# Attention block with rotary embedding, eight cores: v of two head pairs made with tokens on partitions, in products of 256 columns

## The edit

- v of pairs 0 and 1, 2 and 3, 4 and 5 is made together (`v_product`): a tile of 128 tokens of x is the stationary operand, and 256 weight columns, 128 of each pair, stream past it. 36 such matmuls (two token tiles) make one job. The transposes and `raw_v` are gone.
- The bias of v is added where the rows of the attention are split for the output projection.
- In the loop, pairs 1 and 3 ("heavy") carry the k of the next pair and the v of the next two pairs; pairs 0, 2 and 4 ("light") carry q and k of the next pair and q of the one after. v of pairs 0 and 1 is made before the loop, q of pair 1 in the loop.
- The splits of weights, the rope and the order of loads on the queue are placed anew; q has two raw buffers; the ring of exponentials holds 8 tiles and not 12; `acc_sum` shares the first half of `acc`.
- The low part of the last attention rows (first half) is taken on VectorE and not on GpSimd.

```diff
-X_PLAN = {
-    0: [("q", 0, 11)], 1: [("q", 0, 2)], 2: [("q", 0, 2)], 3: [("q", 0, 3)], 4: [("tr", 0, 1)],
-    6: [("q", 1, 5)], 7: [("q", 1, 2)], 8: [("q", 1, 11)], 9: [("k", 0, 2)], 10: [("k", 0, 9)],
-    11: [("k", 0, 4)], 12: [("k", 0, 3)], 13: [("k", 1, 3)], 14: [("k", 1, 7)], 16: [("k", 1, 8)],
-    17: [("v", 0, 2)], 20: [("v", 0, 9)], 21: [("v", 0, 7)], 24: [("v", 1, 13)], 25: [("v", 1, 2)],
-    26: [("v", 1, 3)], 29: [("tr", 1, 0)],
+LIGHT_X_PLAN = {
+    0: [("q", 1, 0, 11)], 1: [("q", 1, 0, 2)], 2: [("q", 1, 0, 2)], 3: [("q", 1, 0, 3)],
+    6: [("q", 1, 1, 5)], 7: [("q", 1, 1, 2)], 8: [("q", 1, 1, 11)], 9: [("k", 1, 0, 2)],
+    10: [("k", 1, 0, 9)], 11: [("k", 1, 0, 4)], 12: [("k", 1, 0, 3)], 13: [("k", 1, 1, 3)], 14: [("k", 1, 1, 7)],
+    16: [("k", 1, 1, 8)], 17: [("q", 2, 0, 2)], 20: [("q", 2, 0, 9)], 21: [("q", 2, 0, 7)],
+    24: [("q", 2, 1, 13)], 25: [("q", 2, 1, 2)], 26: [("q", 2, 1, 3)],
 }
 
-FIRST_X_PLAN = {
-    0: [("k", 0, 9)], 1: [("k", 0, 3)], 2: [("k", 0, 1)], 3: [("k", 0, 5)], 4: [("tr", 0, 1)], 6: [("k", 1, 6)],
-    8: [("k", 1, 12)], 9: [("v", 0, 2)], 10: [("v", 0, 2)], 12: [("v", 0, 4)], 13: [("v", 0, 2)],
-    16: [("v", 0, 8)], 18: [("v", 1, 1)], 19: [("v", 1, 4)], 20: [("v", 1, 1)], 21: [("v", 1, 3)],
-    22: [("v", 1, 3)], 24: [("v", 1, 6)], 29: [("tr", 1, 0)],
+HEAVY_X_PLAN = {
+    0: [("k", 1, 0, 11)], 1: [("k", 1, 0, 3)], 2: [("k", 1, 0, 4)], 3: [("k", 1, 1, 3)], 4: [("k", 1, 1, 5)],
+    5: [("k", 1, 1, 5)], 6: [("k", 1, 1, 5)],
+    10: [("v", 1, 0, 12)], 11: [("v", 1, 0, 8)], 12: [("v", 1, 0, 6)], 13: [("v", 1, 0, 10)],
+    15: [("v", 1, 1, 10)], 16: [("v", 1, 1, 16)], 17: [("v", 1, 1, 4)], 18: [("v", 1, 1, 6)],
+    20: [("v", 1, 2, 14)], 21: [("v", 1, 2, 12)], 22: [("v", 1, 2, 6)], 23: [("v", 1, 2, 4)],
+    25: [("v", 1, 3, 8)], 26: [("v", 1, 3, 8)], 27: [("v", 1, 3, 8)], 28: [("v", 1, 3, 6)], 29: [("v", 1, 3, 6)],
 }
 
-LAST_X_PLAN = {0: [("tr", 0, 1)]}
+
+def is_heavy(pair):
+
+    return pair % 2 == 1 and pair < LAST
 
 
 def x_plan(pair):
-    return LAST_X_PLAN if pair == LAST else X_PLAN if pair else FIRST_X_PLAN
-
-
-def transposes(pair):
-
-    return {i: (pair + j[1], j[2]) for i, jobs in x_plan(pair).items() for j in jobs if j[0] == "tr"}
+    plan = {} if pair == LAST else HEAVY_X_PLAN if is_heavy(pair) else LIGHT_X_PLAN
+    left = {i: [j for j in jobs if pair + j[1] < PAIRS] for i, jobs in plan.items()}
+    return {i: jobs for i, jobs in left.items() if jobs}
...
+    return {max(i for i, jobs in x_plan(pair).items() for j in jobs if j[:3] == job): (job[0], pair + job[1], job[2])
+            for job in {j[:3] for jobs in x_plan(pair).values() for j in jobs}}
+
+
+
+SPLIT_W = {
+    0: {10: ("q", 2), 19: ("k", 2), 28: ("v", 2)}, 1: {7: ("v", 3), 30: ("q", 3)},
+    2: {4: ("k", 3), 10: ("q", 4), 19: ("k", 4), 28: ("v", 4)}, 3: {7: ("v", 5), 30: ("q", 5)}, 4: {4: ("k", 5)}, 5: {},
+}
+LIGHT_ROPE = {7: [("q", 0)], 8: [("q", 1)], 14: [("k", 0), ("k", 1)]}
+HEAVY_ROPE = {5: [("q", 0)], 7: [("q", 1)], 12: [("k", 0), ("k", 1)]}
+LIGHT_ROPE_ADD = {10: [("q", 0)], 11: [("q", 1)], 19: [("k", 0), ("k", 1)]}
+HEAVY_ROPE_ADD = {7: [("q", 0)], 9: [("q", 1)], 14: [("k", 0)], 15: [("k", 1)]}
+HEAVY_ROUND, HEAVY_LOW = {12: "q", 17: "k"}, {13: "q", 18: "k"}
...
-W_BUF = {"q": 0, "k": 1, "v": 0}
-
-POOL_SETUP, DVE_SETUP = 8, 6
-
-RING = 12
+START_W = 3
+
+
+def w_buf(o, e):
+    return {"q": 0, "k": 1, "v": e % 2}[o]
+
+
+def last_use(o, e):
+
+    return (o, e - e % 2, 3) if o == "v" else (o, e, 1)
+
+
+def w_before(o, e):
+
+    return max((j for j in W_ORDER[:W_AT[o, e]] if w_buf(*j) == w_buf(o, e) and j not in (("v", 0), ("v", 1))),
+               key=lambda j: W_AT[j])
+
+
+V_JOBS, V_HEADS, V_SLOTS = 4, 4, 5
+
+
+def v_base(e):
+    return 1 if e // 2 == 1 else 0
+
+
+def v_slot(e, h):
+
+    if e == 1:
+        return 1 - h
+    return v_base(e) + 2 * (e % 2) + h if e > 1 else 2 + h
...
-RING = 12
+START_W = 3
+
+
+def w_buf(o, e):
+    return {"q": 0, "k": 1, "v": e % 2}[o]
+
+
+def last_use(o, e):
+
+    return (o, e - e % 2, 3) if o == "v" else (o, e, 1)
+
+
+def w_before(o, e):
+
+    return max((j for j in W_ORDER[:W_AT[o, e]] if w_buf(*j) == w_buf(o, e) and j not in (("v", 0), ("v", 1))),
+               key=lambda j: W_AT[j])
+
+
+V_JOBS, V_HEADS, V_SLOTS = 4, 4, 5
+
+
+def v_base(e):
+    return 1 if e // 2 == 1 else 0
+
+
+def v_slot(e, h):
+
+    if e == 1:
+        return 1 - h
+    return v_base(e) + 2 * (e % 2) + h if e > 1 else 2 + h
+
+
+POOL_SETUP, DVE_SETUP = 8, 5
+
+RING = KT
...
-        vs = [sb(f"vs{h}", [P, KT, 3 * D], f32r) for h in range(2)]
+        vs = sb("vs", [P, V_SLOTS, KT, 3 * D], f32r)
         p_hi, p_lo = sb("p_hi", [P, RING, Q], f32r), sb("p_lo", [P, KT // 2, Q], f32r)
-        acc, acc_sum, sum_hi = sb("acc", [P, 2, Q]), sb("acc_sum", [P, Q]), sb("sum_hi", [P, Q], f32r)
+        acc, sum_hi = sb("acc", [P, 2, Q]), sb("sum_hi", [P, Q], f32r)
         sum_lo = sb("sum_lo", [P, Q], f32r)
+        acc_sum = acc[:, 0]
...
+        def w_pairs(e, low):
+
+            both = p_flat[:, 2 * low * C:2 * low * C + 2 * C] if e < 2 else (w_lo if low else w_hi)[:]
+            return both.rearrange("p (b c) -> p b c", b=2)
+
+        def v_part(e, j, low):
+
+            at = v_base(e)
+            return vs[:, at:at + V_HEADS, 2 * j:2 * j + 2, (1 - low) * D:(2 - low) * D].rearrange("p s t d -> p t s d")
...
-                        pool.wait_ge(fold_done, unit)
+                        pool.wait_ge(sumlo_done, unit)
...
-            def v_hi(e, h):
-                act.wait_ge(x_done, X_AT["tr", e, h] + 1)
+                a.copy(hi[o][:], raw(o, e)[:]).then_inc(qkhi_done[o], 1)
+
+            def v_hi(e, j):
+
                 if e:
-
-                    act.wait_ge(pv_done, (e - 1) * TILES + (h + 1) * TILES // 2)
-                a.copy(vs[h][:, :, D:2 * D], bx[:].rearrange("p (t d) -> p t d", d=D)).then_inc(vhi_done, 1)
+                    act.wait_ge(x_done, X_AT["v", e, j] + 1)
+
+                    act.wait_ge(pv_done, (e - 1) * TILES + KT + 2 * j + 2)
+                else:
+                    act.wait_ge(first_v_done, j + 1)
+                bank = bx[:] if e else first_v_banks[j]
+                a.copy(v_part(e, j, 0), bank.rearrange("p (t s d) -> p t s d", t=2, s=V_HEADS)).then_inc(vhi_done, 1)
...
-                a.copy(att_hi(t, half), att[:, t, half * Q:half * Q + Q]).then_inc(atthi_done, 1)
+                a.activation(att_hi(t, half), att[:, t, half * Q:half * Q + Q], ACT.Identity,
+                             bias=bias[:, t, 2:3]).then_inc(atthi_done, 1)
...
-            def v_lo(e, h):
-                dve.wait_ge(vhi_done, e * 2 + h + 1)
-                v.tensor_tensor(vs[h][:, :, 0:D], bx[:].rearrange("p (t d) -> p t d", d=D),
-                                vs[h][:, :, D:2 * D], ALU.subtract).then_inc(x_free, 1)
+                v.tensor_tensor(lo(o, e), raw(o, e)[:], hi[o][:], ALU.subtract).then_inc(qklo_done[o], 1)
+
+            def v_lo(e, j):
+                dve.wait_ge(vhi_done, e // 2 * V_JOBS + j + 1)
+                bank, free = (bx[:], x_free) if e else (first_v_banks[j], first_v_free)
+                v.tensor_tensor(v_part(e, j, 1), bank.rearrange("p (t s d) -> p t s d", t=2, s=V_HEADS),
+                                v_part(e, j, 0), ALU.subtract).then_inc(free, 1)
...
-                v.tensor_tensor(att_lo(t, half), att[:, t, half * Q:half * Q + Q], att_hi(t, half),
-                                ALU.subtract).then_inc(attlo_done, 1)
+                v.scalar_tensor_tensor(att_lo(t, half), att[:, t, half * Q:half * Q + Q], bias[:, t, 2:3],
+                                       att_hi(t, half), ALU.add, ALU.subtract).then_inc(attlo_done, 1)
...
+            v_lo(0, 0)
+            v_lo(0, 1)
             for i in range(8):
+                if i == 2:
+                    v_lo(0, 2)
                 if i == 4:
                     qk_lo(0, "k")
                 maximum(("max", 0, 0, 0, i))
-            v_lo(0, 0)
-            split_next("k", 1)
+            v_lo(0, 3)
+            split_w("k", 1, w_raw[:])
...
+            def v_product(e, i, j, bank):
+
+                token, n = 2 * j + i // PROD, i % PROD
+                t, kind = divmod(n, 3)
+                xt, low = ((xn_hi, 0), (xn_hi, 1), (xn_lo, 0))[kind]
+                at = i // PROD * V_HEADS * D
+                return t_.matmul(bank[:, at:at + V_HEADS * D], xt[:, t * N + token * P:t * N + token * P + P],
+                                 w_pairs(e, low)[:, :, t * P:t * P + P], start=n == 0, stop=n == PROD - 1)
...
-            def transpose_v(e, h):
-                pe.wait_ge(x_free, X_AT["tr", e, h])
-                if e == 0:
-                    pe.wait_ge(first_free, 3 * HALVES)
-                else:
-
-                    pe.wait_ge(x_free, X_AT["v", e, 1] + 1)
-                part = slice(h * D, h * D + D)
-
-                t_.matmul(bx[:, 0:D], raw["v"][part, 0:P], ident[part, part], start=True, stop=True)
```

(144 more changed lines are left out.)

178 lines of the change are left out of this document (82 added, 96 removed).

## What the kernel has to compute

```python
def _apply_rope_cat(t, rope):
    sin, cos = jnp.split(rope, 2, axis=-1)
    return t * cos + _rot_half(t) * sin
...
# B, H, W, C = 8, 32, 32, 768; N = 1024 tokens, nh = 12, hd = 64
qkv = jnp.einsum('bnc,cd->bnd', x.reshape(B, N, C), qkv_w) + qkv_b
qkv = qkv.reshape(B, N, 3, nh, hd).transpose(2, 0, 3, 1, 4)
q, k, v = (qkv[0], qkv[1], qkv[2])
q = _apply_rope_cat(q, rope)
k = _apply_rope_cat(k, rope)
attn = jnp.einsum('bhqd,bhkd->bhqk', q * SCALE, k)
attn = jax.nn.softmax(attn, axis=-1)
out = jnp.einsum('bhqk,bhkd->bhqd', attn, v)
out = out.transpose(0, 2, 1, 3).reshape(B, H, W, C)
return jnp.einsum('bhwc,cd->bhwd', out, proj_w) + proj_b
...
x = x + _L0_conv_ref(_gn(x), L0_conv_rope, ...)
```

## Where the time went without the edit

| what | value |
|---|---|
| time, median of 3 runs | 520.9 us (519.47 to 521.04) |
| the profiled execution's own time | 518.67 us |
| its span on the slowest core (all cores) | 516.9 us (513.2 to 516.9) |
| TensorE matmuls busy | 481.2 us, 93% |
| VectorE busy | 412.2 us, 80% |
| GpSimd busy | 361.5 us, 70% |
| ScalarE busy | 349.8 us, 68% |
| share of TensorE in the chain of waits that ended last | 59% |
| share of VectorE in it | 18% |

### One profiled run, no edit

One profiled execution on the slowest core, in us unless ns is written; L12 is line 12 of the kernel. 1 busy time (PEld: TensorE's weight loads), 2 busy tenths in 40 slices (PEclk: granted clock), 3 DMA queues, 4 the chain that ended last, 5 costly groups with the idle time before them and its releaser, 6 DMA issues.

```text
span 516.9 us, 7059 instructions; the slowest of 8 cores (513.2 to 516.9 us)
## 1 busy us (share of the span) xinstructions
PE 481.2 (93%) x2104; PEld 374.1 (72%) x2104; DVE 412.2 (80%) x625; ACT 349.8 (68%) x606; POOL 361.5 (70%) x273
## 2 busy tenths in 40 slices
PE   0899999989999999999999999999999898899996
PEld 0687577766887777887778877778777576677874
DVE  4775679988788989779898799897798788875565
ACT  0533467878778787878797687878778886555510
POOL 6000049987579997888997699977989899644310
PEclk9999999999999999999999999999999988999999
DMA  8726621330622435315325226162136582200008
GB/s 231 185 79 168 143 70 34 81 82 22 154 73 68 101 68 120 81 43 124 75 58 118 73 72 133 32 154 61 53 81 149 130 213 103 62 2 0 21 11 243
DMA packets 24229, 48.72 MB, mean 94 GB/s; under 512 B 9344, under 2 KB 9344, under 8 KB 24192
## 3 DMA queue, kind: packets, MB, share of 16 engines
q1 hardware_dynamic: 24192, 48.28, 37.7%
HBM read 19.80 MB, written 3.19 MB: 44 GB/s over the span
## 4 chain that ended last, share of the span: by engine, by line
PE 59%; DVE 18%; issue 9%; ACT 8%; DMA 3%; SPq 1%; POOL 1%; ACTq 0%; DVEq 0%; POOLq 0%
PE bx L1024 14%; DVE maxes L850 7%; PE bx L1042 7%; PE u L1105 6%; PE by L1129 5%; PE u L1099 5%; PE st L1087 5%; PE st L1086 5%; DVE p_lo L829 4%; PE st L1024 3%; ACT st L634 2%; DMA att<-xT 2%; DVE raw_k L835 2%; PE by L1135 2%; PE u L1024 2%
## 5 line engine op out<-in xcount | busy, mean ns | idle before, releaser
L633 ACT ACTIVATE p_hi<-st 128x512 fp32r<-128x512 f32 x192 | 115.1, 600 | 74.8 <-PE st L1087 72.6
L829 DVE TENSOR_TENSOR p_lo<-st,p_hi 128x512 fp32r<-128x512 f32 x192 | 130.7, 683 | 23.1 <-ACT st L634 22.2
L850 DVE TENSOR_REDUCE maxes<-by 128x1 f32<-128x512 f32 x192 | 124.6, 683 | 20.9 <-PE by L1129 20.6
L545 POOL TENSOR_TENSOR acc<-acc,p_hi 128x512 f32<-128x512 f32 x92 | 127.9, 1412 | 17.6 <-ACT p_hi L633 12.3
L634 ACT ACTIVATE st<-st 128x512 f32<-128x512 f32 x192 | 114.7, 597 | 0.0
L540 POOL TENSOR_TENSOR acc<-p_hi 128x512 f32<-128x512 f32 x46 | 62.5, 1381 | 47.6 <-ACT p_hi L633 47.6
L1105 PE MATMUL u<-p_lo,vs 128*128 128x512 f32 x192 | 77.5, 403 | 4.3 <-DVE p_lo L829 2.7
L1099 PE MATMUL u<-p_hi,vs 128*128 128x512 f32 x192 | 77.9, 406 | 3.0 <-issue 3.0
L1086 PE MATMUL st<-qa,ka 128*128 128x512 f32 x192 | 75.6, 394 | 0.8 <-ACT qb L671 0.8
L1087 PE MATMUL st<-qb,kb 128*128 128x512 f32 x192 | 75.6, 394 | 0.0
L1024 PE MATMUL bx<-xn_hi,w_hi 128*128 128x512 f32 x174 | 68.5, 393 | 0.2 <-DVE w_lo L818 0.2
(11 more groups left out here) (215 smaller groups left out, 802.5 us busy)
## 6 DMA issues: line engine op xcount, KB each, us to landing
w_raw<-wqkv SPq DMA_DIRECT2D x16, 384.0 KB, 3.9
ka<-k_hi SPq DMA_DIRECT2D x24, 256.0 KB, 4.3
att<-xT SPq DMA_DIRECT2D x6, 512.0 KB, 9.2
rot<-raw_q SPq DMA_DIRECT2D x48, 64.0 KB, 2.0
qa<-q_hi SPq DMA_DIRECT2D x12, 256.0 KB, 3.0
qb<-q_hi SPq DMA_DIRECT2D x12, 256.0 KB, 3.7
qa<-raw_q SPq DMA_DIRECT2D x12, 256.0 KB, 4.3
kb<-raw_k SPq DMA_DIRECT2D x12, 256.0 KB, 4.3
```

The source lines that it names most:

```text
L545: m = g.tensor_tensor(acc[:, j], acc[:, j], tile(2 * r + j), ALU.add)
L633: a.activation(p_hi[:, n % RING], st[:, n % ST], ACT.Exp, scale=SCALE).then_inc(hi_done, 1)
L829: v.tensor_tensor(p_lo[:, n % (KT // 2)], st[:, n % ST], p_hi[:, n % RING], ALU.subtract).then_inc(lo_done, 1)
L850: v.tensor_reduce(maxes[:, i // 2, i % 2:i % 2 + 1], by[:, bank], AX.X, ALU.max, negate=True).then_inc(y_free[bank], 1)
```

## Timing with the edit

The kernel now needs 7.9% more time.

The kernel became slower: 560.3 us (median; the undisturbed runs lie between 559.8 and 560.6) against 520.2 us, a ratio of 1.0786 with a 95% interval of 1.0769 to 1.0803. The predicted 513 us missed, and so did the direction. A ratio of 1.01 is 5.2 us.

A forecast was written before the change was run, and what follows sets the result against it. TensorE was taken to bound the kernel: 520.9 - 9.6 (transposes) + 2.2 (narrower products) - 2 (moved projection) + 2 (ring and first scores) = 513.5 us; predicted 513 us, between 507 and 521.

The forecast's parts named there:

- TensorE sets the pace, and what it no longer has to do shortens the kernel.: Middle pairs: TensorE, busy 66.8 of 68 us, bounds the kernel; removing its work shortens it, relieving ScalarE alone would not.
- The removed transposes, 9.6 us: Chain of v: twelve groups of transposes at 0.80 us each no longer run on TensorE, 9.6 us saved.
- the products of 256 columns, 0.12 us each and 2.2 us more in all: Product of v: 432 matmuls of 256 columns replace 216 of 512; with overlapped loads about 0.12 us each, 2.2 us added.
- the strongest way to a slower kernel: Product of v: loads not hidden, 0.155 us per matmul, 17.3 us added, 528.6 us in all; slower overall had chance 0.15.
- The net saving: TensorE's work on v: 9.6 us of transposes removed less 2.2 us added by narrower products, 7.4 us.
- 36 products moved from pair 4 to pair 0, forecast at 2 us gained: Projection work moved: pair 0 grows about 3 us, partly filling idle time; pair 4 gives 5 us; net gain 2 us.
- 2 us for the smaller ring and the first scores: ScalarE waits sooner for GpSimd's sums with eight tiles; first scores wait for v's last split piece; together 2 us lost.

## Afterwards

### Why the prediction was wrong

**The main cause.** The change made the kernel 7.9% slower (520 to 560 us), and all of it is time in which TensorE waited or ran at half clock: the two together rose by 45.1 us. The change put the VectorE and GpSimd operations at new places, and in pairs 1 and 3 some of them came just ahead of VectorE's sums at the turn from one unit (one head, 512 queries) to the next, where TensorE may not go on before VectorE has read the finished unit out of its bank. TensorE waited up to 4.0 us at a turn and ran at half clock behind it. Moving operations alone, with all the new products kept, took the ratio to the kernel before from 1.079 to 1.037: 21.5 of 40.8 us. For that half the cause is shown; why the other half of the waits is there stays open. The rope, additions and rounding of pairs 1 and 3 back in their old places, together with some products moved to the turns, gave 10.5 us; the products alone gave nothing. GpSimd's rope moved away from a weight split gave 7.6 us more. The weight splits of pairs 0 and 2, moved away from the additions of the rope, gave 3.4 us.

**"TensorE sets the pace, and what it no longer has to do shortens the kernel."** This is the step that failed. It was read from a stretch in which TensorE was busy 66.8 of 68 us; the pairs themselves took 69.8 us, with 68.6 busy, so the reading was right for the old order of work. It was carried over to a new one. In pairs 0 to 4 its idle time and what the lower clock took rose from 8.8 to 58.8 us, and 35.6 us of lengthening stand in the two pairs that got the products of v.

**The removed transposes, 9.6 us, and the products of 256 columns, 0.12 us each and 2.2 us more in all.** The second was right: the starts lie 0.12 us apart, so the strongest way to a slower kernel, a load that is not hidden (0.155 us each), was the wrong fear. The net saving was put at 7.4 us; over the whole kernel TensorE's work, with idle time, clock and start taken out, shrank by 4.7 us. So this saving came, and 45.1 us of idle time and half clock stood against it.

**36 products moved from pair 4 to pair 0, forecast at 2 us gained.** The idle time of pair 0 was to take in some of the work, and pair 4 to give 5 us back. Pair 0 grew by 6.2 us (65.1 to 71.3), not 3, and pair 4 gave back nothing: 70.7 us for 69.8. The work of pair 4 on TensorE did shrink, but idle time and clock took 10.5 us there for 1.2 before. With no projections left behind tile 16, TensorE waits for VectorE there, and a wait of 2.2 us at tile 24 brings the half clock. That step was off by 9 us.

**2 us for the smaller ring and the first scores.** The right order of size for what it named: with eight tiles in place of twelve and nothing else changed the old kernel took 1.0011 of its time (0.9998 to 1.0024), and the first scores came 1.0 us later. What it left out is that the change also placed the rope and the splits of weights anew, and no price was put on that. The rows that priced it were in the profile before: VectorE's split of weights is 1.01 us when GpSimd is idle, 1.51 us on average over the kernel and 2.07 us at its longest, the rope additions of k 0.69 and 1.30 us. Work that is stretched by another engine, next to a hand-over with no slack, was the risk.

**How 1 us becomes 5.** A split of weights has both inputs in SBUF. One that takes 1.01 us alone took 4.71 us while GpSimd ran four rope operations in a row, and 1.06 us once these stood one to two tiles later; TensorE's wait for it fell from 5.5 to 1.8 us. The Trainium skill, "SBUF — State Buffer", section "Who interferes with whom", says that a VectorE operation with two SBUF inputs contends with a GpSimd operation that reads SBUF, and that the later one blocks until the first has finished. The trace agrees on who is hit, since the low parts of the exponentials, which have one input in PSUM, stayed at 0.68 us; and where the split began first it took 1.02 us and GpSimd's operation beside it 1.99 us for 1.26. But here the split was held through three whole operations and not one, and the measurement decides. Not every run of operations holds it so: in the changed kernel, at the same tile, the split took 1.05 us with GpSimd busy all the time, and GpSimd's next two took 3.65 us for 2.53. Why it got in there is open.

**What stays open.** With all these edits the kernel is still 3.7% slower than before, 19 us. By the profile 7.7 and 6.9 us stand in pairs 1 and 3 (77.5 and 77.0 us), 3.6 in pair 0, 1.8 in pair 2 and 1.0 in pair 4, less 4.4 us won in pair 5 and the tail. What is left in pairs 1 and 3 is again idle time and clock and not work: 8.9 and 8.5 us for 1.2 and 1.7 before. Their waits left are of 1.3 to 1.8 us at tiles 8, 15 and 23, the first for a weight split that the products at tile 8 need. Only two other orders of the products were tried; whether a better one removes these waits, or the four jobs of v through one bank do not fit beside the rest, stays open. The rope of q at tile 9 and the last places of the splits are places that neither kernel had, and it was not tried whether they would also shorten the kernel before.

### What to carry to other kernels

When a change takes work off a saturated engine but also reorders the others, price the reordering first. At each point where the saturated engine hands over to another, look what stands ahead of the hand-over in the other engine's program, how long it takes in the trace at its worst (not its mean, and not alone), and whether the saturated engine has anything to do meanwhile. Where something waits behind a VectorE operation with both inputs in SBUF, keep it away from GpSimd operations that follow each other without a pause. Work moved into a stage where its engine had idle time is not free, and work taken from a stage may return only idle time.

### What the runs showed of the hardware

- One wait costs TensorE twice. In pairs 1, 3 and 4 the granted clock fell to half behind the long waits and stayed there for 3.3 to 6.5 us of work each time; that took 17.7 us (6.5 + 8.2 + 3.0) beside 32.3 us of idle time. It is not settled by the length of one wait: behind 1.8 us at tile 23 of pair 0 the clock stayed full in the kernel after, and it fell behind a wait of the same length at the same tile when products had been moved in pairs 1 and 3, which come later. In the kernel before it fell behind 1.4 us.
- A VectorE operation with both inputs in SBUF took 1.0 us with GpSimd idle. Queued GpSimd operations of 1.26 to 1.3 us stretched it to 1.9 to 2.1 us where it was held through about one of them, 2.8 us through the rest of one and a whole one, and 4.7 us through three whole ones.
- Matmuls of 256 columns with a weight load each start 0.12 us apart at full clock, half of the 0.23 us of 512 columns: here the load of 128 x 128 was wholly hidden behind 256 columns.
